# Weights of a six-layer local-attention kernel: loads cut into pieces of 128 KB, each released by a quarter of a step's projections

## Chip, cores and metric

The kernel runs on the 8 cores of one Trainium2 chip. Each core computes one sequence of the batch with the same program and the same weights; the cores don't talk to each other. The metric is the device time of the slowest core in microseconds (us). Each core has a TensorE (PE in the profile), VectorE (DVE), ScalarE (ACT), GpSimd (POOL) and SyncE (SP). In this kernel SyncE issues every transfer between HBM and the on-chip memory.

## What is computed

x has shape (8, 512, 128), float32. It is normalised over its last axis to xn. Two branches read xn, and the result is x + s * silu(f).

- s is one causal attention of a single head of width 128 (q, k, v projections, softmax, output projection and bias).
- f is the outcome of six layers. Each layer is a local attention and a feed-forward part, both behind a token shift, both with a residual:

```python
for i in range(DEPTH):                                   # DEPTH = 6
    x = attn_layer(shift_tokens(x), Wqkv[i], q_scale[i], k_scale[i], Wo[i]) + x
    x = ffn_layer(shift_tokens(x), ln_g[i], ln_b[i], W1[i], b1[i], W2[i], b2[i]) + x
```

`attn_layer` projects 128 channels to q, k and v of 16 heads with 64 columns each, divides q and k by their norms, scales them, turns them by rotary tables, and lets each window of 32 tokens look at itself and at the window before it. `ffn_layer` is a layer norm, a hidden layer of 2 x 341 columns with an exact GELU gate, and an output layer. The weights of one layer are Wqkv (128 x 3072), Wo (1024 x 128), W1 (128 x 682) and W2 (341 x 128).

## The kernel before

**Tiles and steps.** A sequence of 512 tokens is cut into NT = 4 tiles of 128. A step is one tile of one layer, so there are STEPS = 24 steps; step n is tile n % 4 of layer n // 4. Windows reach only backwards, so a tile of the next layer can begin as soon as the same tile of this layer is finished, and the steps follow each other without a break between layers. Five engines work on different stages of different steps at once. Each engine's program is written out by hand as a loop over slots s (-3 to 30) with the same calls in each slot (`for s in SLOTS`); an engine works through its list strictly in order and waits on semaphores. There is no planner.

**The stages of a step n.** TensorE projects the tile to q and k in four quarters of 512 columns, `project(n, 0)` to `project(n, 3)`. Each is three matmuls of 128 x 512, since weights and input are each split into a high and a low part. The last matmul of quarter c raises `projected` to 4 n + c + 1. ScalarE squares, VectorE and GpSimd turn and scale; norms are computed on VectorE (`norms`, a chain of nine small operations). TensorE transposes q and k (`transpose_qk`), multiplies them window by window (`scores`, 128 small matmuls a step), and shifts them by the maxima. The probabilities are transposed (`transpose_p`) and mixed with the input rows (`mix`); `values` multiplies the mixed rows by the value weights (in `wvo_sb`, 32 matmuls of 128 x 128), `attend` by the output weights (in `wvo_sb` too). After that come layer norm and feed-forward part with the weights in `wf_sb` (`affine`, `hidden`, `gelu`, `gated_values`, `ffn_out`), and `layer_output` writes the next layer's input and raises `xs_ready`.

In TensorE's slot s the order is, cut to what matters here: `project(s - 2, 3)`, the transposes of k for step s - 3, `mix(s - 4, 0)`, `scores(s - 3, ...)`, `values(s - 4, ...)`, `attend(s - 4, ...)`, `project(s - 1, 0)`, `project(s - 1, 1)`, the transposes of q for step s - 2, `project(s - 1, 2)`, `transpose_p(s - 3, ...)`.

**The weights and their loads** (all in the `sync` block, L315 to L372):

- The q and k weights of a layer come in WCH = 4 chunks of 512 columns (256 KB each) into `wst`, which has two buffers (`load_split`, L317). ScalarE rounds a chunk to `w_hi` (`split_high`, L490, operation on L497), GpSimd subtracts to get `w_lo` (`split_low`, L397, operation on L402) and raises `w_lo_ready`. A chunk numbered g = 4 layer + c may be loaded once chunk g - 2 has been split. In the loop, chunk s % 4 of layer s // 4 + 1 is loaded in slot s and split in the place of step s (`next_weights_high`, between `square(n, 2)` and `square(n, 3)`; `next_weights_low`, behind `turn(n, 0)`).
- The value and output weights of a layer are one load of 1 MB into `wvo_sb`, W1, W2 and the vectors one load of 537.5 KB into `wf_sb`; both have two buffers, by layer (`load_output`, L324; `load_ffn`, L337). Layer 0's are issued in slot 1, layer L's in slot 4 (L - 1) + 3. From layer 2 on the first waits for `attended` and the second for `xs_ready` of the last step that used the buffer.
- `load_rotary` (L330) broadcasts 1 KB to 128 partitions (128 KB) for the rotary factors of a layer; `aw` (256.5 KB) holds the weights of the single causal attention.

SyncE has no other work than these loads and the four stores of the result at the end. Its list is in order too: a load whose wait isn't met holds up all loads behind it. `project(n, 0)` of step 0 comes after `xs_lo` of step 0 (VectorE, L931), this after `xs_hi` (ScalarE, L633), and on ScalarE `xs_hi` stands behind the high splits of all four chunks of layer 0.

Of the kernel before, what the change touches and what calls it, by code (L numbers as in the profile page):

```python
# [22 lines left out]
NT = T // P  # L23
# [14 lines left out]
WF = 2 * F + NCH * C + NVEC  # L38

# [15 lines left out]
WCH = 4  # L55

# [93 lines left out]
def build(nc, x, wqk, wvo, wf, qsc, tabs, masks, eyes, eyes_b, aw, out):  # L150
    with ExitStack() as ctx:
# [164 lines left out]
        def _(sp):  # L316
            def load_split(layer, c):  # L317

                g = WCH * layer + c
                if g >= 2:  # L320
                    sp.wait_ge(w_lo_ready.sem, g - 1)
                sp.dma_start(wst[:, g % 2], wqk[layer, :, 512 * c:512 * c + 512]).then_inc(s_wst[g % 2], 16)

            def load_output(layer):  # L324

                if layer >= 2:
                    sp.wait_ge(attended.sem, attended.of((layer - 1) * NT - 1, 1))
                sp.dma_start(wvo_sb[:, layer % 2], wvo[layer]).then_inc(s_wvo[layer % 2], 16)
# [8 lines left out]
            def load_ffn(layer):  # L337

                if layer >= 2:
                    sp.wait_ge(xs_ready.sem, xs_ready.of((layer - 1) * NT - 1, 2))  # L340
                sp.dma_start(wf_sb[:, layer % 2], wf[layer]).then_inc(s_wf[layer % 2], 16)
# [3 lines left out]
            load_split(0, 0)  # L345
            load_split(0, 1)
            sp.dma_start(tab_sb[:], tabs).then_inc(s_tabs, 16)
            load_rotary(0)
            load_split(0, 2)
            load_split(0, 3)  # L350
            sp.dma_start(mask_sb[:], masks).then_inc(s_masks, 16)
            sp.dma_start(eye_b[:], eyes_b).then_inc(s_masks, 16)
            load_rotary(1)
            for s in SLOTS:
                for layer, c in weight_chunks(s):
                    load_split(layer, c)
                if s >= 0 and s % NT == 0 and s // NT + 2 < DEPTH:
                    load_rotary(s // NT + 2)
                if s == 1:
                    load_output(0)  # L360
                    load_ffn(0)
                if s >= 0 and s % NT == 3 and s // NT + 1 < DEPTH:
                    load_output(s // NT + 1)
                    load_ffn(s // NT + 1)
                if s == NT:
                    sp.dma_start(aw_sb[:], aw).then_inc(s_aw, 16)
# [122 lines left out]
        def _(act):  # L489
            def split_high(layer, c):  # L490

                g = WCH * layer + c
                act.wait_ge(s_wst[g % 2], 16 * (g // 2 + 1))
# [96 lines left out]
            def gelu(n, j):  # L590
# [3 lines left out]
                if j == 0:  # L594
                    act.wait_ge(s_wf[n // NT % 2], 16 * (n // NT // 2 + 1))
# [149 lines left out]
        def _(dve):  # L745
# [149 lines left out]
            def affine(n):  # L895
# [3 lines left out]
                dve.wait_ge(s_wf[n // NT % 2], 16 * (n // NT // 2 + 1))  # L899
# [158 lines left out]
        def _(pe):  # L1058
# [116 lines left out]
            def values(n, j):  # L1175
# [5 lines left out]
                pe.wait_ge(s_wvo[n // NT % 2], 16 * (n // NT // 2 + 1))  # L1181
# [243 lines left out]
```

## Time and profile before

| | |
|---|---|
| time, median of 3 runs | 521.69 us (521.24 to 521.76) |
| profiled execution, its own time | 521.69 us |
| its span, slowest core (core 0) | 519.6 us |
| spans of the eight cores | 515.0 to 519.6 us |
| TensorE busy | 457.4 us (88%) |
| VectorE, ScalarE, GpSimd busy | 415.0, 393.9, 368.2 us |
| chain that ended last | TensorE 68%, VectorE 11%, issue 10%, ScalarE 5% |
| data moved by the 16 DMA engines | 19.53 MB, mean 38 GB/s |
| of it the queue of SyncE's loads | 18.48 MB, 12.3% of the engines' time |
| instruction blocks (queue q8) | 53 packets, 0.87 MB |

The span runs from the first to the last instruction on a core; the profiled execution's own time is the span and what lies around it. Start times in a row are us from the span's start. "Busy" for TensorE means that a matmul was in the pipeline. "Issue" in the chain is time in which an engine waited for nothing that the profile shows. PEclk is the granted clock of TensorE, 1.00 for 2.4 GHz and 0.50 for 1.2 GHz. A name such as `ring<-mixed,wvo_sb` says what an operation writes and reads; L1060 is the one line on which all matmuls are issued, so matmuls are told apart by their tiles.

### The profile page before, as it was taken

Reading aid. Unit: us, or ns where it says so; the run is one execution under the profiler, and the core shown is the slowest. Engines: PE = TensorE matmul, PEld = TensorE weight load, DVE = VectorE, ACT = ScalarE, POOL = GpSimd, SP = SyncE. Lnnn points to the kernel's source line nnn. Section 1 sums busy time; section 2 is a strip of 40 time slices with the busy share of each in tenths; the row PEclk is TensorE's granted clock in tenths of the full one; section 3 lists DMA queues with packets and bytes.
Section 4 is the critical chain, followed back from the end, with each engine's and each line's share of the span. In section 5 each row is a group of like instructions: output and inputs, shape, how many; then the busy total and the mean of one; then the engine's idle time right before and its main releaser. Section 6 shows DMA issues by size and latency. Waiting matters only on the chain.

```text
span 519.6 us, 16421 instructions; the slowest of 8 cores (515.0 to 519.6 us)
## 1 busy us (share of the span) xinstructions
PE 457.4 (88%) x6478; PEld 382.9 (74%) x6502; DVE 415.0 (80%) x859; ACT 393.9 (76%) x753; POOL 368.2 (71%) x239
## 2 busy tenths in 40 slices
PE   3454799999999999999999999999999999999864
PEld 3243687788887878877888877887888788777754
DVE  2668789989989988999998899889898878764323
ACT  2433667988987988897898888889889878967643
POOL 4777868987788787788778789778876877751000
PEclk9997889999999999999999999999999999999865
DMA  5805200002130002200002200002100000000000
GB/s 173 196 24 145 53 1 23 23 3 57 49 93 3 23 21 85 74 25 0 23 23 82 64 23 23 2 26 81 44 1 3 3 2 3 3 0 3 2 1 21
DMA packets 7563, 19.53 MB, mean 38 GB/s; under 512 B 960, under 2 KB 2368, under 8 KB 6720
## 3 DMA queue, kind: packets, MB, share of 16 engines
q1 hardware_dynamic: 7488, 18.48, 12.3%
q8 instruction: 53, 0.87, 0.7%
q14 instruction: 22, 0.18, 0.1%
HBM read 18.21 MB, written 0.26 MB: 36 GB/s over the span
## 4 chain that ended last, share of the span: by engine, by line
PE 68%; DVE 11%; issue 10%; ACT 5%; POOL 4%; DMA 1%; SPq 0%; POOLq 0%; ACTq 0%; DVEq 0%
PE ring L1060 35%; PE pj L1060 14%; PE sc L1060 10%; PE ring L1093 4%; PE ring L1144 4%; ACT kT L521 3%; DVE t L308 2%; PE ring L1154 1%; DMA wst<-wqk_dram 1%; DVE norm_p L754 1%; DVE norm_a L752 1%; POOL t L445 1%; POOL t L425 1%; DVE xs_lo L931 1%; DVE norm_v L797 1%
## 5 line engine op out<-in xcount | busy, mean ns | idle before, releaser
L425 POOL TENSOR_TENSOR t<-t 128x1024 f32<-128x1024 f32 x48 | 113.7, 2368 | 25.1 <-DVE t L783 24.3
L445 POOL TENSOR_TENSOR t<-t,norm_r 128x1024 f32<-128x1024 f32 x48 | 91.4, 1906 | 41.3 <-DVE norm_r L763 41.3
L507 ACT ACTIVATE sq<-pj 128x512 f32<-128x512 f32 x96 | 58.2, 606 | 64.3 <-PE pj L1060 64.2
L783 DVE TENSOR_TENSOR t<-pj,rot 128x512 f32<-128x512 f32 x96 | 65.6, 684 | 17.6 <-ACT sq L507 16.3
L1060 PE MATMUL pj<-w_hi,xs_hi 128*128 128x512 f32 x96 | 46.8, 487 | 24.2 <-DVE xs_lo L931 15.5
L308 POOL TENSOR_TENSOR t<-raw,rot 128x512 f32<-128x512 f32 x48 | 61.5, 1280 | 2.4 <-ACT raw L516 2.4
L455 POOL TENSOR_TENSOR pn<-e,den 128x1024 f32<-128x1024 f32 x24 | 45.7, 1906 | 17.3 <-DVE den L850 17.3
L521 ACT ACTIVATE mixed<-ring 128x512 f32<-128x512 f32 x96 | 52.7, 613 | 3.2 <-PE ring L1060 3.2
L797 DVE TENSOR_REDUCE norm_v<-sq 128x32 f32<-128x2048 f32 x24 | 54.6, 2277 | 0.4 <-ACT sq L507 0.4
L1060 PE MATMUL ring<-mixed,wvo_sb 128*64 128x128 f32 x768 | 54.5, 285 | 0.0
L1093 PE MATMUL ring<-eye,t 128*128 128x128 f32 x384 | 54.2, 279 | 0.0
L1093 PEld LDWEIGHTS ring<-eye,t 128*128 128x128 f32 x384 | 46.4, 144 | 3.9 <-issue 0.6
L1060 PE MATMUL ring<-la,wf_sb 128*128 128x128 f32 (+1 forms) x288 | 46.5, 301 | 1.0 <-DVE la L904 1.0
L1060 PEld LDWEIGHTS ring<-values_sb,wvo_sb 128*128 128x128 f32 x384 | 46.2, 192 | 1.0
L1060 PEld LDWEIGHTS ring<-mixed,wvo_sb 128*64 128x64 f32 x768 | 42.6, 140 | 5.9 <-issue 1.2
L1060 PE MATMUL ring<-values_sb,wvo_sb 128*128 128x128 f32 x384 | 46.8, 275 | 0.0
L1060 PEld LDWEIGHTS pj<-w_hi,xs_hi 128*128 128x128 f32 x96 | 19.5, 203 | 33.4 <-DVE xs_lo L931 12.6
L1060 PEld LDWEIGHTS sc<-kT,qT 64*32 64x32 f32 x3072 | 31.4, 105 | 16.2 <-issue 16.1
L1060 PEld LDWEIGHTS ring<-la,wf_sb 128*128 128x128 f32 (+1 forms) x288 | 35.7, 187 | 7.8 <-DVE la L904 1.2
L1060 PE MATMUL sc<-kT,qT 64*32 64x64 f32 x3072 | 39.1, 224 | 2.4 <-issue 2.4
L1060 PE MATMUL pj<-w_hi,xs_lo 128*128 128x512 f32 x96 | 40.1, 417 | 0.0
L1060 PE MATMUL pj<-w_lo,xs_hi 128*128 128x512 f32 x96 | 39.9, 416 | 0.0
(125 smaller groups left out, 1138.2 us busy)
## 6 DMA issues: line engine op xcount, KB each, us to landing
wst<-wqk_dram SPq DMA_DIRECT2D x24, 256.0 KB, 3.4
wvo_sb<-wvo_dram SPq DMA_DIRECT2D x6, 1024.0 KB, 5.9
wf_sb<-wf_dram SPq DMA_DIRECT2D x6, 537.5 KB, 4.7
qsc_sb<-qsc_dram SPq DMA_DIRECT2D x6, 128.0 KB, 4.9
tab_sb<-tabs_dram SPq DMA_DIRECT2D x1, 512.0 KB, 6.7
mask_sb<-masks_dram SPq DMA_DIRECT2D x1, 384.0 KB, 3.5
aw_sb<-aw_dram SPq DMA_DIRECT2D x1, 256.5 KB, 4.9
x_sb<-x_dram SPq DMA_DIRECT2D x1, 256.0 KB, 2.9
```

Of the source, the lines that this page charges most:

```text
L308: return engine.tensor_tensor(t2[:, g, h:h + 512].rearrange("p (h s d) -> p h s d", h=heads, s=2), src.rearrange("p (h s d) -> p h s d", h ...
L425: nc.gpsimd.tensor_tensor(v, v, t2[:, g, :], ALU.add).then_inc(joined.sem, 1)
L445: nc.gpsimd.tensor_tensor(v, v, norm_r[:, g * H:g * H + H].unsqueeze(2).to_broadcast([P, H, D]), ALU.mult).then_inc(normed.sem, 1)
L455: nc.gpsimd.tensor_tensor(pn[:], e[:], den[:].unsqueeze(2).to_broadcast([P, H, 2 * W]), ALU.mult).then_inc(probs_ready.sem, 1)
L507: nc.scalar.activation(sq[:, c // 2, h:h + 512], pj[c % 2][:], ACT.Square).then_inc(squared.sem, 1)
L521: nc.scalar.activation(dst, src, ACT.Copy).then_inc(sig.sem, 1)
L752: return nc.vector.tensor_tensor(a, y, y, ALU.mult)
L783: last = nc.vector.tensor_tensor(t1[:, n % 2, g, h:h + 512].rearrange("p (h d) -> p h d", h=heads), bank[:].rearrange("p (h d) -> p h d", ...
L797: nc.vector.tensor_reduce(out=norm_v[:], in_=sq[:].rearrange("p g (h d) -> p (g h) d", h=H), op=ALU.add, axis=AX_X).then_inc(reduced.sem, 1)
L1060: return nc.tensor.matmul(to, lhsT, rhs, start=start, stop=stop, skip_group_check=True)
L1093: last = nc.tensor.transpose(bank[:, P * k:P * k + P], t1[:, n % 2, g, c:c + P], eye[:])
L1144: last = nc.tensor.transpose(bank[:, P * k:P * k + P], pn[:].rearrange("p h k -> p (h k)")[:, c:c + P], eye[:])
```

## The change

Three things are changed, all in the SyncE program; the waits of the other engines for the weights only count more (a chunk now raises its semaphore by 32, the output weights by 8 x 16, the feed-forward weights by 4 x 16).

- A chunk of `wst` is loaded as two halves of 256 columns (128 KB each), wvo as 8 pieces of 128 KB, wf as 4 pieces of 134 KB.
- In the loop every load is behind `projected` of its step: `load_pieces(s, c)` waits until quarter c of step s is projected. Behind quarters 0 and 2 come the halves of the next step's chunk, behind quarter 1 of a layer's first step the rotary row of layer + 2, behind each quarter one piece of wvo (two steps from the layer's last step on) or wf (the step after), behind quarter 3 of step 4 `aw`. Layer 0's 12 pieces of wvo and wf come three behind each quarter of step 0.
- Ahead of the loop chunk 0 of layer 1 is issued as well.

```diff
+WVO = HD + PAIRS * C
+WVO_PIECES, WF_PIECES = 8, 4
+LATE = NT - 1
...
-            def load_split(layer, c):
-
-                g = WCH * layer + c
-                if g >= 2:
+            def load_split(layer, c, half):
+
+                g, cols = WCH * layer + c, slice(256 * half, 256 * half + 256)
+                if g >= 2 and half == 0:
                     sp.wait_ge(w_lo_ready.sem, g - 1)
-                sp.dma_start(wst[:, g % 2], wqk[layer, :, 512 * c:512 * c + 512]).then_inc(s_wst[g % 2], 16)
-
-            def load_output(layer):
-
-                if layer >= 2:
+                sp.dma_start(wst[:, g % 2, cols], wqk[layer, :, 512 * c + 256 * half:512 * c + 256 * half + 256]).then_inc(s_wst[g % 2], 16)
+
+            def load_output(layer, k):
+
+                if layer >= 2 and k == 0:
                     sp.wait_ge(attended.sem, attended.of((layer - 1) * NT - 1, 1))
-                sp.dma_start(wvo_sb[:, layer % 2], wvo[layer]).then_inc(s_wvo[layer % 2], 16)
+                cols = slice(WVO * k // WVO_PIECES, WVO * (k + 1) // WVO_PIECES)
+                sp.dma_start(wvo_sb[:, layer % 2, cols], wvo[layer, :, cols]).then_inc(s_wvo[layer % 2], 16)
...
-            def load_ffn(layer):
-
-                if layer >= 2:
+            def load_ffn(layer, k):
+
+                if layer >= 2 and k == 0:
                     sp.wait_ge(xs_ready.sem, xs_ready.of((layer - 1) * NT - 1, 2))
-                sp.dma_start(wf_sb[:, layer % 2], wf[layer]).then_inc(s_wf[layer % 2], 16)
+                cols = slice(WF * k // WF_PIECES, WF * (k + 1) // WF_PIECES)
+                sp.dma_start(wf_sb[:, layer % 2, cols], wf[layer, :, cols]).then_inc(s_wf[layer % 2], 16)
+
+            def load_pieces(s, c):
+
+                if not valid(s):
+                    return
+                sp.wait_ge(projected.sem, projected.of(s, c + 1))
+                layer = s // NT + 1
+                if (s + 1) // NT + 1 < DEPTH and c % 2 == 0:
+                    load_split((s + 1) // NT + 1, (s + 1) % NT, c // 2)
+                if c == 1 and s % NT == 0 and layer + 1 < DEPTH:
+                    load_rotary(layer + 1)
+                if s < 2:
+                    for k in range(3 * c, 3 * c + 3) if s == 0 else ():
+                        load_output(0, k) if k < WVO_PIECES else load_ffn(0, k - WVO_PIECES)
+                elif s >= LATE:
+                    layer, k = (s - LATE) // NT + 1, (s - LATE) % NT * 4 + c
+                    if layer < DEPTH and k < WVO_PIECES:
+                        load_output(layer, k)
+                    elif layer < DEPTH and k < WVO_PIECES + WF_PIECES:
+                        load_ffn(layer, k - WVO_PIECES)
+                if s == NT and c == 3:
+                    sp.dma_start(aw_sb[:], aw).then_inc(s_aw, 16)
...
-            load_split(0, 0)
-            load_split(0, 1)
+            for c in range(2):
+                for half in range(2):
+                    load_split(0, c, half)
...
-            load_split(0, 2)
-            load_split(0, 3)
+            for c in range(2, WCH):
+                for half in range(2):
+                    load_split(0, c, half)
...
+            for half in range(2):
+                load_split(1, 0, half)
             for s in SLOTS:
-                for layer, c in weight_chunks(s):
-                    load_split(layer, c)
-                if s >= 0 and s % NT == 0 and s // NT + 2 < DEPTH:
-                    load_rotary(s // NT + 2)
-                if s == 1:
-                    load_output(0)
-                    load_ffn(0)
-                if s >= 0 and s % NT == 3 and s // NT + 1 < DEPTH:
-                    load_output(s // NT + 1)
-                    load_ffn(s // NT + 1)
-                if s == NT:
-                    sp.dma_start(aw_sb[:], aw).then_inc(s_aw, 16)
+                for c in range(4):
+                    load_pieces(s, c)
```

## Rows read from the trace of the kernel before

**Rows 1.** Cores: us from first to last instruction, mean granted TensorE clock.

```profile
core 0: 519.6 us, clock 0.964
...
core 3: 517.9 us, clock 0.965
```

**Rows 2.** Timeline, VectorE's affine step, 114 to 135 (start us, us).

```profile
115.35 0.41 DVE L904 TENSOR_SCALAR la<-ring,wf_sb 128x128 f32<-128x128 f32 x1
...
133.49 0.41 DVE L904 TENSOR_SCALAR la<-ring,wf_sb 128x128 f32<-128x128 f32 x1
```

**Rows 3.** Timeline of SyncE's issues (start us, us).

```profile
58.74 0.33 SPq L322 DMA_DIRECT2D wst<-wqk_dram  x1
...
59.58 0.43 SPq L366 DMA_DIRECT2D aw_sb<-aw_dram  x1
...
126.51 0.33 SPq L328 DMA_DIRECT2D wvo_sb<-wvo_dram  x1
```

**Rows 4.** Waits of SyncE's queue: us in total, times, longest us.

```profile
SPq L322 <- POOL w_lo L402: 246.6, 19, 19.2
```

**Rows 5.** Chain of waits, core 0, 60 to 78 (start us, us, what).

```profile
61.66 2.36 issue
...
64.74 3.41 PE ring L1060 x32
```

**Rows 6.** Chain of waits, core 3, the same place.

```profile
61.69 1.53 issue
...
63.94 1.90 PE ring L1060 x32
```

**Rows 7.** Busy us (instructions) per engine, granted clock, DMA share, GB/s; core 0.

```profile
63.00:64.00 1.00, 0.00 (x0) 0.00 (x0) 0.00 (x0) 0.00 (x0) 1.00 (x1) 1.00 0.20 69
...
65.00:66.00 1.00, 1.00 (x13) 1.00 (x10) 1.00 (x2) 0.00 (x0) 0.34 (x1) 0.50 0.08 16
```

**Rows 8.** DMA queues, 61.5 to 61.75: packets, MB, share of 16 engines.

```profile
q8 instruction: 1, 0.02, 23.8%
```

**Rows 9.** DMA queues, 135 to 137, all queues and the instruction queue.

```profile
DMA packets 1, 0.02 MB, mean 8 GB/s; under 512 B 0, under 2 KB 0, under 8 KB 0
...
q8 instruction: 1, 0.02, 2.7%
```

**Rows 10.** Chain of waits, core 0, one steady step.

```profile
126.92 1.40 PE pj L1060 x6
...
131.68 0.80 PE pj L1060 x3
...
135.65 0.76 PE sc L1060 x33
```

**Rows 11.** Timeline of TensorE on core 3, 340 to 343.

```profile
341.76 0.87 PE L1060 MATMUL ring<-mixed,wvo_sb 128*64 128x128 f32 x10 [0.49 <-issue]
```

**Rows 12.** Chain of waits, core 0, the same place of two steps.

```profile
269.04 2.91 PE ring L1060 x38
...
343.01 3.30 PE ring L1060 x38
```

**Rows 13.** Instructions on `wst`: issues of the chunks, and their landing.

```profile
L322 SPq DMA_DIRECT2D wst<-wqk_dram x24: 327/328/432, 1.6 to 338.7; - x24
...
DMA to landing us min/median/max: 2.9/3.4/7.0
```

**Rows 14.** Timeline of GpSimd, 62 to 72.

```profile
67.54 1.90 POOL L445 TENSOR_TENSOR t<-t,norm_r 128x1024 f32<-128x1024 f32 x1 [2.20 <-DVE norm_r L763]
```

**Rows 15.** Timeline of all engines, the start.

```profile
1.65 0.90 SPq L322 DMA_DIRECT2D wst<-wqk_dram  x2
...
7.48 2.94 SPq L322 DMA_DIRECT2D wst<-wqk_dram  x2
...
13.72 0.63 ACT L497 ACTIVATE w_hi<-wst 128x512 fp32r<-128x512 f32 x1 [2.48 <-DMA wst<-wqk_dram]
...
16.23 0.77 PE L1060 MATMUL pj<-w_hi,xs_hi 128*128 128x512 f32 x1 [4.02 <-DVE xs_lo L931]
```

More of the change, by code:

```diff
@@ L492, in split_high @@
                 g = WCH * layer + c
-                act.wait_ge(s_wst[g % 2], 16 * (g // 2 + 1))
+                act.wait_ge(s_wst[g % 2], 32 * (g // 2 + 1))
                 if layer >= 2:
@@ L594, in gelu @@
                 if j == 0:
-                    act.wait_ge(s_wf[n // NT % 2], 16 * (n // NT // 2 + 1))
+                    act.wait_ge(s_wf[n // NT % 2], 16 * WF_PIECES * (n // NT // 2 + 1))
                     act.wait_ge(ring_filled, filled(("GATE", n, 0)))
@@ L897, in affine @@
                     return
-                dve.wait_ge(s_wf[n // NT % 2], 16 * (n // NT // 2 + 1))
+                dve.wait_ge(s_wf[n // NT % 2], 16 * WF_PIECES * (n // NT // 2 + 1))
                 dve.wait_ge(xhat_ready.sem, xhat_ready.of(n, 1))
@@ L1180, in values @@
                 pe.wait_ge(mixed_ready.sem, mixed_ready.of(n, WPT))
-                pe.wait_ge(s_wvo[n // NT % 2], 16 * (n // NT // 2 + 1))
+                pe.wait_ge(s_wvo[n // NT % 2], 16 * WVO_PIECES * (n // NT // 2 + 1))
                 bank = job("U", n, j)
```

## Prediction

> **What bounds the kernel now.** I read the cores first, then the chain of waits by stretches, then the DMA queue's own waits. The eight cores compute the same program, each on its own sequence; core 0 is the slowest with 519.6 us and core 3 has 517.9 [rows 1]. The profiled execution took 521.69 us, so 2.1 us lie around core 0's span; the median of the runs shown is 521.69 too, so the sum needs no correction. In the steady stretch a step, from one row of VectorE's affine step to the next, lasts 133.49 - 115.35 = 18.14 us [rows 2], although the 1 MB load of wvo is issued in the middle of exactly that step, at 126.51 [rows 3]. So a large load as such costs a steady step nothing. SyncE spends 246.6 us in 19 waits for the low halves of the weights [rows 4]: the queue is ahead of its work and waits for buffers.
>
> What loads do cost must be in the places that differ from this pattern, and there are two. **The stall at 61.66**: in the middle of the second step's scores TensorE stops for 2.36 us with no releaser, goes on at 64.02, and then needs 3.41 us for 32 matmuls (mixed by wvo) [rows 5]. Core 3 has the same stop at the same place of the scores, 1.53 us long, and needs 1.90 us for the same 32 [rows 6]. The difference of 1.5 us is the clock: on core 0 it was granted in full while TensorE stood still, and is 0.50 (1.2 GHz) from 65 on [rows 7]. What was TensorE waiting for? Its next block of instructions: one packet of the instruction queue (0.02 MB) starts between 61.5 and 61.75 and takes 0.95 us (23.8% of 16 engines over 0.25 us) [rows 8], and TensorE goes on some 1.5 us after it. That packet lies inside a burst of data: from 58.74 to 59.58 SyncE issued three loads, a chunk (256 KB), a rotary row (128 KB) and aw (256 KB) [rows 3], 640 KB in all. Between 135 and 137 there is such a packet too, with no data packet beside it [rows 9], and the chain goes on with the scores at 135.65 without a gap [rows 10]. **The stretch at 341**: core 3 stops 0.49 us among the matmuls with mixed [rows 11], and on core 0 the 38 matmuls of that place take 3.30 us in place of the 2.91 of another step [rows 12]; the last 256 KB chunk had been issued at 338.7 [rows 13].
>
> **The change part by part.** Loads are now released by `projected`, which TensorE raises at the end of each quarter of a step's projections, and not by the low split on GpSimd.
>
> Where they land. In a steady step the quarters end at about 127.6, 128.3, 130.7 and 132.5 (the first two are the six matmuls from 126.92, the last the three from 131.68) and the scores begin at 135.65 [rows 10]. A 256 KB chunk lands in 2.9 us at least and 3.4 in the median [rows 13]. Half as many bytes alone in the queue should not need more than 2.9: the last piece is down by 135.4. Before, the chunk was issued around the first scores (58.74 [rows 3] against 61.66 [rows 5]). Bytes thus leave the stretch of short matmuls, in which TensorE uses up its instructions fastest, and go to one of long matmuls. No new wait is late: a chunk's second half is issued a step less a quarter before ScalarE splits it (some 15 us against 3 to 5 for the landing), wvo and wf come two steps or more before their use. What stands behind the new waits on SyncE are only other loads and, after all steps, the output; the older waits (low split, attended, xs_ready, rot_ready) were met a step before. Cost 0; if that cover failed, the landing of one piece, at most 2.9 us, would show per layer.
>
> The stall. Around 58 to 65, between one step's last quarter and the next one's first, nothing is issued any more: aw moves behind step 4, the rotary row to its second quarter, the chunk's halves behind quarters one and three. So the block is fetched on free engines. Bounds: nothing left of the stall, or all of the 2.36. The nearest row is the quiet fetch [rows 9], with no gap; but this one falls inside the scores, so I leave 0.3 us: -2.1 on core 0, -1.2 on core 3. The clock: at 1.53 us of standing still core 3 kept its pace [rows 6], so at 0.3 core 0 should: -1.5, and -0.1 for the rest of the slow stretch. Both ends: 0 and -1.6. What is late next: GpSimd's multiplication by the norms waits 2.20 us for VectorE there [rows 14], and VectorE is busy until about 63 with work that doesn't hang on the stall, so the maxima can begin only some 0.6 us after the scores would end. I give 0.4 of the gain back (bounds 0 and 1.5).
>
> The 341 stretch: -0.3 on core 0 and -0.5 on core 3, between 0 and that.
>
> wvo and wf of layer 1 (1.5 MB) move from the second step's start to steps 3 to 5. By the steady step that such a load left as it was [rows 2, 3] this is worth 0; the bounds are -0.4 and 0.4 (one issue).
>
> The start. The first projection begins at 16.23 because of this chain: chunks 0 and 1 are issued from 1.65; the third chunk's issue waits for the low split and goes out at 7.48, the fourth right after the second low split (the row's 2.94 us span both issues); it is split at 13.72, behind it xs_hi and xs_lo stand in the queues [rows 15]. An issue takes 0.45 us (0.90 for two). Each chunk is now two, so its last byte is asked for 0.45 later, and half as many bytes follow. Once for chunk 0 and 1 (hidden partly behind x's 256 KB, which are still moving) and once for chunk 3: bounds -0.3 (the smaller second half lands earlier by more than the issue) and +1.4 (three issues in full). I take +0.4, about one issue, since the bytes asked for ahead hide the rest.
>
> The Trainium skill's page DMA: Bandwidth & Descriptors, section Bandwidth, advises to batch transfers to 1 MiB or more, and its fit (for transfers issued from GpSimd) gives 2.3 us for 128 KB and 2.6 for 256 KB: an estimate of +0.45 - 0.3 = +0.15 us for the one chunk that counts, in place of my 0.4, and a sum of 518.9. The rule speaks against the change, but only where a transfer is waited for; the steady rows show none.
>
> **Sum.** Core 0: 519.6 - 2.1 - 1.6 + 0.4 - 0.3 + 0.4 = 516.4. Core 3: 517.9 - 1.2 + 0.4 - 0.5 + 0.4 = 517.0, which is then the slowest. With the 2.1 us around it: **519.1 us**, 2.6 us or 0.5% faster. All at the good ends, core 3 gives 517.9 - 1.53 - 0.5 - 0.3 = 515.6, or 517.7; TensorE's clock in the last steps, which differs from core to core, may take another 0.5.
>
> **Rivals.** (1) *The stall stays, since the fetch is late of itself.* TensorE runs through a block in the scores so fast that even a free engine can't bring the next in time. For it: the stop is at the same instruction on both cores shown. Against it: its length differs, 1.53 and 2.36, though the program is the same, and the quiet fetch costs nothing. Time: 521.7 + 0.4 - 0.3 = 521.8. A result of this kind also follows if a DMA engine serves the two queues in turn, so that the fetch waits for a small part of a load whatever its size. The Trainium skill says that it does (DMA: Bandwidth & Descriptors, Queues, rings and completion order: turn by turn, a packet at a time); here the packet starts 2.8 to 3.0 us after the chunk's issue [rows 3, 8], about as long as a whole chunk takes to land [rows 13]. That speaks for a wait behind the whole chunk, but no row tells when the block was asked for.
>
> (2) *The stall goes, the gain doesn't.* VectorE and GpSimd were the true pace of those two steps, or the clock falls anyway. Then some 1 us is left of 3.7: 521.7 - 1.0 - 0.3 + 0.4 = 520.8. For it: the wait for norms [rows 14]. Against it: core 3 ends those 32 matmuls at 65.84 and core 0 at 68.15 with the same work on VectorE [rows 5, 6].
>
> (3) *Slower: the pieces meet other fetches.* Loads come four times a step now, and a fetch that starts in the projections and is needed early in the scores would be put behind one. It decides from the point where a piece is still moving at the first score, which needs a landing of over 3.1 us behind the last quarter (135.65 - 132.5), as chunks in the start have (up to 7.0 [rows 13]). Price: each such stop costs like the one at 61.66, 2.4 us; with two of them 519.1 + 4.8 = 523.9. Against it: pieces of 128 KB, alone in the queue.
>
> **How the numbers follow.** Forecast 0.60, rival 1 0.15, rival 2 0.12, rival 3 0.13. No change is within 0.2% (1.04 us), what a measurement of this kernel can tell: 520.65 to 522.73. The forecast itself runs from 517.2 to 521.0 and gives nearly all of its chance to faster; rival 2 is split between faster and the same, rival 1 is the same with a little slower: faster 0.65, same 0.20, slower 0.15. The range of 8 in 10 takes in rivals 1 and 2 and leaves out rival 3: 517.2 to 522.1.
>
> **What would show it.** Right: no gap before 64 in TensorE's scores on any core; that packet of the instruction queue with no data beside it; 32 matmuls with mixed in 1.9 us everywhere; the first projection at 16 to 17; steady steps of 18.15; core spans closer together. Wrong: the gap is there without data (rival 1); the gap is gone and the matmuls with mixed wait for ScalarE or VectorE (rival 2); new idle time without a releaser in any steady step (rival 3); ScalarE's first splits over 1 us later.

## The result and the profile after

The changed kernel takes 519.68 us (median of 12 runs, 517.93 to 521.12) against 521.82 for the kernel before on the same occasion (12 runs): a ratio of 0.9955, 95% interval 0.9942 to 0.9968. Some executions of every kernel fall into a slower state (one of these 12 before, with 559.49 us), and the ratios leave them out. A second comparison, made later with the experiments, gives 518.43 against 521.16: 0.9953 (0.9938 to 0.9968). The change is worth 0.45%, 2.1 us by the one comparison and 2.7 by the other. It isn't the slowest core alone that gains: over all cores of the second comparison's executions the mean span is 514.7 us against 516.9. The profiled execution took 520.23 us, 2.1 more than the span of its slowest core.

The cores (us from first to last instruction, mean granted clock); the slowest is another one than before [rows 1]:

```profile
core 0: 513.9 us, clock 0.974
core 1: 518.1 us, clock 0.974
...
core 3: 515.5 us, clock 0.979
```

The page, by DMA queue (packets, MB, share of 16 engines) and by transfer (KB each, median us from issue to landing):

```profile
q1 hardware_dynamic: 19584, 18.48, 13.5%
q8 instruction: 53, 0.87, 0.7%
...
wst<-wqk_dram SPq DMA_DIRECT2D x48, 128.0 KB, 2.3
...
qsc_sb<-qsc_dram SPq DMA_DIRECT2D x6, 128.0 KB, 4.6
```

The same 18.48 MB now take 13.5% of the engines' time where they took 12.3%, in more and smaller packets; the steady steps below don't show it. A half chunk lands in 2.3 us.

SyncE's issues on core 0 (start us, us). The first row spans two halves of a chunk, issued at 50.73 and at 54.51; the second half is down by 56.84, and between 54.9 and 68.1 nothing goes out:

```profile
50.73 4.10 SPq L325 DMA_DIRECT2D wst<-wqk_dram  x2
...
68.10 0.33 SPq L325 DMA_DIRECT2D wst<-wqk_dram  x1
68.48 0.90 SPq L332 DMA_DIRECT2D wvo_sb<-wvo_dram  x2
```

The DMA queues from 58.5 to 60.5 on core 0 (packets, MB, share): the instruction packet, which begins at 59.18, is alone, where three loads stood beside it [rows 3, 8].

```profile
DMA packets 1, 0.02 MB, mean 8 GB/s; under 512 B 0, under 2 KB 0, under 8 KB 0
...
q8 instruction: 1, 0.02, 4.2%
```

The chain of waits on core 0 (start us, us, what), the stretch of [rows 5]:

```profile
60.23 0.66 PE sc L1081 x45
60.89 0.98 issue
61.87 0.72 PE sc L1081 x45
62.59 1.90 PE ring L1081 x32
```

The stop is still there, behind the same 45 recorded matmuls of the scores, but is 0.98 us long and not 2.36, and the 32 matmuls with mixed take 1.90 us and not 3.41. The windows say why (busy us per engine, granted clock, DMA share, GB/s; compare [rows 7]): TensorE stands still in a single microsecond and the clock stays at 1.00.

```profile
61.00:62.00 1.00, 0.13 (x16) 0.13 (x23) 1.00 (x2) 0.40 (x2) 0.49 (x1) 1.00 0.00 0
...
65.00:66.00 1.00, 1.00 (x11) 1.00 (x10) 0.86 (x6) 1.00 (x2) 0.00 (x0) 1.00 0.00 0
```

GpSimd's wait for the norms, 2.20 us before [rows 14], is 1.49:

```profile
66.05 1.91 POOL L466 TENSOR_TENSOR t<-t,norm_r 128x1024 f32<-128x1024 f32 x1 [1.49 <-DVE norm_r L784]
```

A steady step is as long as before (VectorE's affine step, 111.56 - 93.37 = 18.19 us; [rows 2] gave 18.14):

```profile
93.37 0.41 DVE L925 TENSOR_SCALAR la<-ring,wf_sb 128x128 f32<-128x128 f32 x1
111.56 0.41 DVE L925 TENSOR_SCALAR la<-ring,wf_sb 128x128 f32<-128x128 f32 x1
```

The stretch at 341 on core 3 has kept a part of its gap, 0.23 us for 0.49 [rows 11]:

```profile
340.94 0.87 PE L1081 MATMUL ring<-mixed,wvo_sb 128*64 128x128 f32 x10 [0.23 <-issue]
```

And the start on core 1, now the slowest: the fourth chunk is split at 16.66 (13.72 on core 0 before, [rows 15]), the first projection begins at 18.92.

```profile
16.66 0.63 ACT L518 ACTIVATE w_hi<-wst 128x512 fp32r<-128x512 f32 x1 [1.94 <-DMA wst<-wqk_dram]
...
18.92 0.77 PE L1081 MATMUL pj<-w_hi,xs_hi 128*128 128x512 f32 x1 [5.17 <-DVE xs_lo L952]
```

Read on all eight cores, the mean time from the first projection to VectorE's first affine step fell from 59.8 to 57.5 us. That is 2.3 us: 1.1 less stop (1.98 to 0.92), and the clock, which fell behind the stop on six cores and now on none. What a fall costs can be read inside the kernel before: from TensorE's restart to the first affine step the six cores with a fall took 13.65 us in the mean, the other two 12.05, so 1.6 each and 6/8 x 1.6 = 1.2 in the mean of the eight. From the first to the last affine step the mean is 421.6 before and 422.1 after.

### The profile page after: what moved, and what is told of

Its sections match the earlier page's. It is cut to its first block, busy times and chain, and to the rows that moved or that the text cites. A ratio compares the mean times of both kernels' runs of the same rounds, so it can differ in the third digit from the quotient of the medians.

```text
span 518.1 us, 16564 instructions; the slowest of 8 cores (513.6 to 518.1 us)
## 1 busy us (share of the span) xinstructions
PE 454.4 (88%) x6502; PEld 378.6 (73%) x6502; DVE 414.3 (80%) x859; ACT 393.0 (76%) x753; POOL 367.9 (71%) x239
## 3 DMA queue, kind: packets, MB, share of 16 engines
q1 hardware_dynamic: 19584, 18.48, 13.5%
## 4 chain that ended last, share of the span: by engine, by line
PE 70%; DVE 11%; issue 9%; ACT 5%; POOL 2%; DMA 1%; SPq 0%; ACTq 0%; POOLq 0%; DVEq 0%
PE ring L1081 36%; PE pj L1081 14%; PE sc L1081 10%; PE ring L1114 4%; PE ring L1165 4%; ACT kT L542 3%; DVE t L311 2%; DMA wst<-wqk_dram 1%; PE ring L1175 1%; DVE norm_p L775 1%; DVE norm_a L773 1%; DVE norm_v L818 1%; DVE den L864 1%; DVE xs_lo L952 1%; POOL t L466 1%
## 5 line engine op out<-in xcount | busy, mean ns | idle before, releaser
L528 ACT ACTIVATE sq<-pj 128x512 f32<-128x512 f32 x96 | 58.3, 607 | 63.5 <-PE pj L1081 63.5
L311 POOL TENSOR_TENSOR t<-raw,rot 128x512 f32<-128x512 f32 x48 | 61.4, 1279 | 2.4 <-ACT raw L537 2.4
L1114 PE MATMUL ring<-eye,t 128*128 128x128 f32 x384 | 52.8, 274 | 0.0
L1081 PE MATMUL ring<-mixed,wvo_sb 128*64 128x128 f32 x768 | 52.4, 279 | 0.0
L1081 PEld LDWEIGHTS ring<-mixed,wvo_sb 128*64 128x64 f32 x768 | 41.1, 136 | 5.5 <-issue 0.8
L1081 PE MATMUL ring<-pT_hi,x_hi 64*128 64x256 f32 x192 | 33.6, 336 | 7.2 <-ACT kT L542 6.7
```

Of the source, the lines that this page charges most:

```text
L311: return engine.tensor_tensor(t2[:, g, h:h + 512].rearrange("p (h s d) -> p h s d", h=heads, s=2), src.rearrange("p (h s d) -> p h s d", h ...
L528: nc.scalar.activation(sq[:, c // 2, h:h + 512], pj[c % 2][:], ACT.Square).then_inc(squared.sem, 1)
L1081: return nc.tensor.matmul(to, lhsT, rhs, start=start, stop=stop, skip_group_check=True)
L1114: last = nc.tensor.transpose(bank[:, P * k:P * k + P], t1[:, n % 2, g, c:c + P], eye[:])
```

## The experiments

The table is from each kernel's profiled execution: the stop in the second step's scores (mean of 8 cores, and from to), the cores on which the clock fell to 0.50 behind it, the first projection (mean), the time from there to VectorE's first affine step (mean), and the ratio of the timed runs to those of the kernel before on the same occasion. The stop and the times are means over cores, while the ratio goes by the slowest core, so the two need not move together.

| kernel | stop, us | falls | first proj. | to affine | ratio (95%) |
|---|---|---|---|---|---|
| before | 1.98 (1.52-2.36) | 6 | 16.5 | 59.8 | 1 |
| the change | 0.92 (0.71-1.26) | 0 | 17.4 | 57.5 | 0.9955 (0.9942-0.9968) |
| f1, the same again | 0.95 (0.70-1.26) | 0 | 16.9 | 57.7 | 0.9953 (0.9938-0.9968) |
| e1, layer 0's chunks whole | 0.78 (0.44-0.99) | 0 | 16.7 | 57.5 | 0.9947 (0.9933-0.9960) |
| f2, the same as e1 | 0.81 (0.44-0.99) | 0 | 16.9 | 57.4 | 0.9950 (0.9931-0.9968) |
| e2, pieces, issued as before | 1.50 (0.99-2.35) | 1 | 16.7 | 58.3 | 0.9995 (0.9972-1.0019) |
| e3, whole, behind projections | 0.81 (0.70-1.26) | 0 | 16.9 | 57.7 | 0.9961 (0.9948-0.9974) |
| e4, row and aw back in the burst | 2.98 (2.09-4.54) | 8 | 16.5 | 61.4 | 1.0043 (1.0024-1.0061) |
| e6, before, row and aw moved | 1.77 (1.52-1.82) | 8 | 16.4 | 60.5 | 0.9992 (0.9977-1.0007) |
| e5, before + 64 instructions | none there | 0 | 16.8 | 58.5 | 0.9995 (0.9978-1.0012) |
| f4, before + 128 | 1.84 (0.26-2.74), later | 0 | 16.6 | 58.8 | 1.0028 (1.0006-1.0050) |
| e7, e1 + 64 | none there | 0 | 16.6 | 57.2 | 0.9942 (0.9925-0.9960) |
| e8, e1 + 128 | 0.26-0.53, later | 0 | 17.0 | 57.0 | 0.9949 (0.9926-0.9973) |
| f3, e3 + 128 | 0.26-0.60, later | 0 | 17.5 | 57.3 | 0.9948 (0.9929-0.9966) |

### Size against time of release

**e2_pieces_old_release**: the pieces of the change, issued where the kernel before issues its loads.

```diff
-                for c in range(4):
-                    load_pieces(s, c)
+                for layer, c in weight_chunks(s):
+                    for half in range(2):
+                        load_split(layer, c, half)
...
+                    for k in range(WVO_PIECES):
+                        load_output(layer, k)
```

> Size alone: every load is cut as in the changed kernel (chunks in halves, wvo in 8, wf in 4 pieces), but issued where the kernel before issued it, all pieces of a load one behind the other. Theory A (what counts is which data is in flight when TensorE asks for its next block of instructions, not the size of a load): the stop in the second step's scores stays at 1.5 to 2.4 us, the clock falls behind it on the cores with more than 1.8 us, and the halves at the start cost 0.8 us: ratio 1.000 to 1.003. Rival (the fetch gets in between small loads): stop of 0.7 to 1.0 us, ratio 0.995.

**e3_whole_new_release**: the converse, whole loads (256 KB to 1 MB), each behind a quarter's projections (against the changed kernel).

```diff
-                if (s + 1) // NT + 1 < DEPTH and c % 2 == 0:
-                    load_split((s + 1) // NT + 1, (s + 1) % NT, c // 2)
+                if (s + 1) // NT + 1 < DEPTH and c == 0:
+                    load_split((s + 1) // NT + 1, (s + 1) % NT)
...
+                if s % NT == 3 and c == 0 and s // NT + 1 < DEPTH:
+                    load_output(s // NT + 1)
```

> Release alone: loads of 256 KB to 1 MB as in the kernel before, issued behind the quarters of the projections (chunk behind quarter 0, rotary behind 1, wvo behind quarter 0 of a layer's last step, wf behind quarter 0 two steps on, layer 0's wvo and wf in step 0, aw behind quarter 3 of step 4). Theory A: stop of 0.7 to 1.0 us in the second step's scores, no fall of the clock, start as before: ratio 0.992 to 0.994, as good as or better than the changed kernel. Rival (the pieces are what matters; a 1 MB load behind the projections reaches into the next scores and stops TensorE there): new stops in the steps with wvo, ratio 0.998 or more.

e3 keeps the gain (0.9961, less than the 0.992 to 0.994 expected, though the stop and the clock are as theory A had them) and e2 loses it (0.9995; the intervals of the two overlap only between 0.9972 and 0.9974). In e3's chain on core 0 the stop is 0.70 us:

```profile
62.80 0.70 issue
```

In e2 the halves, the row and aw go out at the old place (SyncE's issues on core 4), and the stop there is 2.35 (chain); it is the core that ended last, and the only one on which the clock fell.

```profile
59.19 0.80 SPq L325 DMA_DIRECT2D wst<-wqk_dram  x2
60.03 0.54 SPq L338 DMA_DIRECT2D qsc_sb<-qsc_dram  x1
60.62 0.43 SPq L373 DMA_DIRECT2D aw_sb<-aw_dram  x1
```

```profile
62.12 2.35 issue
```

So of the two things that the change does, it is the release that brings the time. The smaller size at the old place does shorten the stop in the mean (1.98 to 1.50, with 0.99 to 2.35 where 1.5 to 2.4 were expected), and the time to the first affine step (59.8 to 58.3), but no gain in the time can be told. The timed runs say where it goes: the mean span of all cores is 516.5 us against 517.0 before, but the slowest core lies 2.8 us above that mean in place of 2.5. That single cores with a long stop do this, as core 4 in the profiled execution, fits; it wasn't tried by itself.

### The burst alone

**e4_burst_back**: the change, with only the rotary row (128 KB) and aw (256 KB) issued where they stood before.

```diff
-                if c == 1 and s % NT == 0 and layer + 1 < DEPTH:
+                if c == 1 and s % NT == 0 and layer + 1 < DEPTH and s != NT:
...
-                if s == NT and c == 3:
+                if s == 2 and c == 3:
+                    sp.wait_ge(w_lo_ready.sem, 7)
+                    load_rotary(3)
                     sp.dma_start(aw_sb[:], aw).then_inc(s_aw, 16)
```

> The changed kernel, but the rotary row of layer 3 and aw (128 and 256 KB) are issued where the kernel before issued them, as the second step's scores begin (when chunk 6 has been split). Theory A: the stop grows again from 0.7-1.3 to 1.3-2.4 us, and on the cores where it passes 1.8 us the granted clock falls to 0.50 behind it: 0.6 to 3 us slower than the changed kernel, ratio 0.997 to 1.001. Rival (the fetch is late of itself, the data beside it doesn't matter): stop and time as in the changed kernel, 0.9955.

**e6_two_moved**: the kernel before, with only these two issued one slot later, so that the 256 KB chunk stays alone.

```diff
-                if s >= 0 and s % NT == 0 and s // NT + 2 < DEPTH:
+                if s >= 0 and s % NT == 0 and s // NT + 2 < DEPTH and s != NT:
...
-                if s == NT:
+                if s == NT + 1:
+                    load_rotary(3)
                     sp.dma_start(aw_sb[:], aw).then_inc(s_aw, 16)
```

> The kernel before with two loads moved: the rotary row of layer 3 and aw are issued one slot later, behind the next chunk, so that the 256 KB chunk alone is in flight as the second step's scores begin. Theory A: the stop shrinks from 1.5-2.4 to 1.0-1.8 us and the clock stays at 1.00 on most cores or all; a good half of the change's gain, ratio 0.996 to 0.998. Rival (a chunk alone delays the fetch as much as 640 KB do): ratio 1.000.

Both missed. e4 is slower than the kernel before. Its stops are 2.09 to 2.37 us on five cores and 3.46, 4.54 and 4.54 on three, and the clock falls on all eight. On core 3 the issues, and the chain:

```profile
58.54 0.33 SPq L338 DMA_DIRECT2D qsc_sb<-qsc_dram  x1
58.92 0.48 SPq L370 DMA_DIRECT2D aw_sb<-aw_dram  x1
```

```profile
61.45 4.54 issue
65.99 0.97 PE sc L1083 x47
66.96 3.61 PE ring L1083 x32
```

The loads' queue there from 58 to 63.4, in which there is no packet of TensorE's queue, and from 63.25 to 63.5, in which it begins (packets, MB, share):

```profile
q1 hardware_dynamic: 157, 0.17, 27.2%
```

```profile
q8 instruction: 1, 0.02, 25.6%
```

In 5.4 us 0.17 MB were moved, by engines that were busy a quarter of the time: the row, spread over all partitions, is slow to land (a median of 4.6 us to landing after and 4.9 in e4, half a chunk 2.3 and 2.5), and the instruction packet comes after it. In e6, where only the chunk is ahead of it, the stops are 1.80 to 1.82 on seven cores, hardly better than with all three (1.98 in the mean), and the clock falls behind them on all eight cores. On core 0, issue and chain:

```profile
59.18 0.33 SPq L322 DMA_DIRECT2D wst<-wqk_dram  x1
```

```profile
62.10 1.82 issue
63.92 0.72 PE sc L1061 x45
64.64 3.11 PE ring L1061 x32
```

This speaks for a delay by what is issued first, not by the sum of the burst. In e6 the packet starts 2.2 to 2.5 us after the chunk's issue on every core, in the kernel before 2.1 to 3.1; in e4 2.6 to 3.0 us after the row's on six cores, 4.0 and 4.9 on two. Those two are the cores on which the row itself took longest to land (4.8 and 5.6 us, against 3.3 to 3.9 on the others). The same holds in all four kernels with loads issued just ahead (the kernel before, e2, e4, e6; 32 cores): the packet begins between 1.3 us before and 0.2 us after the landing of the load that was issued first. In e2 that is a half chunk, down in 2.1 to 2.7 us where the whole one of the kernel before takes 2.7 to 3.3, which fits the shorter stops there. TensorE then goes on 1.2 to 1.6 us after the packet's end, behind every stop of 0.6 us and more in the first two steps of all these kernels. That also tells where core 0's stop of 3.46 us in e4 comes from. Its packet begins only 2.6 us behind the row, but takes 2.55 us itself (79.7% of 16 engines over 0.2 us, from 59.9 to 60.1), where it takes 0.9 us on the neighbouring core:

```profile
q8 instruction: 1, 0.02, 79.7%
```

Why the row lands so differently from core to core is open.

### Moving the border

**e5_fill64** and **f4_before_fill128**: the kernel before with 16 or 32 matmuls of one column more at its start (64 or 128 instructions), which move every later border between two instruction blocks to an earlier point of the program. (A block is what one packet of the instruction queue brings, 0.02 MB; a border is where one block ends and the next begins.) **e7_e1_fill64**, **e8_e1_fill128** and **f3_whole_fill128** do the same to e1 and e3.

```diff
+            for _ in range(16):
+                mm(ring[3][0:1, 0:1], avg[:, 0:1], avg[:, 0:1])
```

> The kernel before, all loads as they were, with 16 float32 matmuls of one column (64 instructions, result unused) put into TensorE's program in the idle time ahead of the first projection. They shift every border between blocks of 256 instructions by 64, so the border that lay inside the second step's scores lies ahead of the place where TensorE runs fast. Theory A (the stop is the wait for a block of instructions): no stop of over 0.5 us in the second step's scores, no fall of the clock at 62 to 65, ratio 0.992 to 0.995 although no load was touched; a new stop elsewhere would show as idle time without a releaser. Rival (the stop is something else at this place, such as the loads' writes or a queue): stop of 1.5 to 2.4 us at the same place, ratio 1.000.

In e5 the stop in the second step's scores is gone on all cores, as theory A had it, but the time isn't better (0.9995): a new stop stands in the first step's scores. TensorE on core 7 (idle time before the row in brackets), SyncE's issues there, and, of core 4, TensorE and the packet of its queue from 38 to 40:

```profile
48.30 0.43 PE L1060 MATMUL sc<-kT,qT 64*32 64x64 f32 x6 [5.00 <-issue]
```

```profile
40.99 0.33 SPq L322 DMA_DIRECT2D wst<-wqk_dram  x1
41.36 0.43 SPq L328 DMA_DIRECT2D wvo_sb<-wvo_dram  x1
41.83 0.43 SPq L341 DMA_DIRECT2D wf_sb<-wf_dram  x1
```

```profile
41.94 1.49 PE L1060 MATMUL sc<-kT,qT 64*32 64x64 f32 x128
```

```profile
q8 instruction: 1, 0.02, 3.0%
```

On core 7 the packet begins at 46.0, 5 us after the first of these loads (1.8 MB in all), and TensorE stands for 5.00 us; six cores stop, for 2.46 to 6.96. On cores 1 and 4 the packet begins at 37.5 and 38.6, 1.8 and 2.5 us ahead of the first load, and there is no stop; on all six others it begins 2.5 us or more behind that load. So within one execution of one program the stop is there where the packet comes behind the loads. The loads are not all of it, though: e7 below has the same border with no load beside the packet, and stops of 1.4 to 1.8 us. In the time the new stops cost what the old one did. Here too the slowest core stands apart: over the timed runs the mean span of all cores is 515.7 us against 517.1 before, but the slowest lies 3.4 us above that mean in place of 2.5.

The clock of core 7 is 0.50 from 48 on, but that is not the stop's doing. A slow stretch of some 7 us or more that begins between 43 and 51 stands on every core of every kernel here, with and without a stop ahead of it, as on core 7 of the kernel before (the window from 46 to 47):

```profile
46.00:47.00 1.00, 0.00 (x0) 0.00 (x0) 1.00 (x1) 0.00 (x0) 1.00 (x1) 0.50 0.06 12
```

> The changed kernel with whole chunks at the start (e1) and the 64 added instructions of e5. Theory A (what is left of the stop, 0.7 to 1.2 us, is the fetch's own time, which no release of loads removes): the rest of the stop goes, 0.7 to 1.2 us faster than e1, ratio 0.992 to 0.994, about as e5. Rival (the rest is not the fetch): as e1, 0.9947 or above.

> As e7 with 32 matmuls (128 instructions) in place of 16. Theory A: the stop depends on where the borders fall and on nothing else of the added work; at 128 the border behind lies in the matmuls with mixed of the second step, where a stop of up to 1 us may come back, so a time between e7 and e1. Rival (the added matmuls help by keeping TensorE active): at least as fast as e7.

> Whole loads behind the projections (e3) with the 128 added instructions of e8. Theory A (neither size nor the remaining place of the borders matters any more once no fetch is late): the first projection to the first affine step in about 57.0 us, against 57.7 in e3, ratio 0.993 to 0.995. Rival (a load of 1 MB behind the projections stops TensorE somewhere): a gap without a releaser in a step with wvo.

e7 misses its expectation, by which the rest of the stop would go. It has stops of 1.4 to 1.8 us in the first step's scores on seven cores, though on core 0 the data are down by 39.9 and the packet begins at 41.3: a rest like the one of the change, and longer. On the eighth, core 2, the packet begins 21.9 us behind the first projection and not 24.3 to 25.1 as on the seven, while a half chunk is still on its way, and there is no stop; on cores 1 and 4 of e5 it was 21.2. So a core that gets its packet early is spared with loads beside it or without, and what makes it early is open. e8 and f3 have only short stops, among the matmuls with mixed (TensorE on core 0 of e8):

```profile
63.65 1.22 PE L1086 MATMUL ring<-mixed,wvo_sb 128*64 128x128 f32 x17 [0.28 <-issue]
```

All three lie at 0.994 to 0.995, within the intervals of the change, so e8's rival (the added matmuls help as such) is not told from theory A. The time to the first affine step fell another 0.3 to 0.6 us, which the spread of such runs hides.

> The kernel before, no load touched, with 128 added instructions in TensorE's idle time at the start. With 64 the stop had only moved to the first step's scores, where 1.5 MB are in flight. With 128 no border lies in the first or second step's scores behind a fetch asked for in them. Theory A: no stop over 0.5 us, clock kept, first projection to first affine step 57 us in place of 59.8, ratio 0.993 to 0.995: the whole gain of the change with no load moved. Rival (the loads' place itself is worth something, by writes or by what the other engines do): 0.997 or more.

Missed. The same 640 KB are in flight when the block of the new border is wanted, and on core 1 it stops TensorE for 2.74 us:

```profile
65.61 1.22 PE L1060 MATMUL ring<-mixed,wvo_sb 128*64 128x128 f32 x17 [2.74 <-issue]
```

and yet the clock stays at 1.00 (windows of the same core):

```profile
64.00:65.00 1.00, 0.00 (x0) 0.00 (x0) 0.97 (x2) 0.00 (x0) 0.88 (x1) 1.00 0.31 103
...
66.00:67.00 1.00, 1.00 (x17) 0.83 (x14) 0.25 (x2) 1.00 (x3) 0.64 (x1) 1.00 0.06 16
```

So a border moved by hand only finds the next burst; what the release does holds wherever the border falls (e7, e8, f3). f4 is slower than the kernel before, though its profiled execution is not (spans of 518.4 us at most against 519.6). Over the timed runs its cores are as fast in the mean (516.8 us against 516.9) but lie farther apart, the slowest 3.8 us above the mean in place of 2.2. What sets them apart is not shown.

### The start

**e1_start_whole**: the change, with layer 0's four chunks loaded whole. **f1_changed_again** and **f2_start_whole_again** are the change and e1 once more, side by side on one chip.

```diff
             for c in range(2):
-                for half in range(2):
-                    load_split(0, c, half)
+                load_whole(0, c)
```

> The changed kernel, but the four chunks of layer 0, ahead of the loop, are loaded whole (256 KB) again. Theory A (the halves at the start cost issues and landings on the way to the first projection, 0.8 us in the mean of the cores and some 1.7 us on the slowest): first projections back to 15.0 to 17.4, time 0.8 to 1.7 us under the changed kernel, ratio to before about 0.993. Theory B (the late start of the changed kernel's slowest cores is chance, the size of a load at the start means nothing): first projections as scattered as before, time as the changed kernel's, ratio 0.9955. Both: stop in the second step's scores 0.7 to 1.3 us, clock 1.00 behind it.

> The changed kernel once more, on the same chip as the next run, to size the halves at the start. Theory A' (the start scatters by chance, by which core gets its first chunks when): first projections between 15 and 19 us in both, times within 0.5 us of each other. Theory B' (the halves cost the 0.8 us by which the mean first projection of the changed kernel's first profile was late): this one slower by 0.8 to 1.7 us.

> e1 once more (whole chunks at the start), beside the changed kernel. Theory A': as the run before within 0.5 us, ratio about 0.995. Theory B': 0.8 to 1.7 us faster than it.

The first comparison, on two occasions, favoured e1 (518.46 against 519.68, and first projections at 16.7 against 17.4). Side by side it is 518.78 (e1) against 518.43 (the change), with the first projection at 16.9 in both. Over the four kernels with halves at the start (the change, e2, e4, f1) it is 16.8 in the mean, and over the ten with whole chunks too. The halves cost nothing that these runs can show; a single core varies by over 4 us (14.4 to 19.0), more than the whole change is worth.

## Why the prediction was right, and where not

The forecast of 519.1 us stands against 519.68 and, later, 518.43. The sign was right, and so was the mechanism in the main: a block of instructions that comes sooner, and a clock that no longer falls. How much of the stop would be left, what is given back, and the 341 stretch were mis-sized, and that the sum is close owes something to their cancelling. Its steps:

**The stop: right in kind, mis-sized in what is left.** It shrank because no data are in flight (e2 against e3, and e4). But I left 0.3 us and 0.92 are left in the mean: a block fetched on free engines is late too at this place. I had read the quiet fetch [rows 9], with no gap behind it, as the nearest row; why that one is in time and this one is not, no row here shows. The packet begins at 59.18 on core 0 and TensorE goes on at 61.87, some 2.7 us later (2.4 in the kernel before), while in the stretch ahead of the scores it needs only 1.7 us to reach the border. So rival 1 (late of itself) was right for about half of the stop: the mean went from 1.98 to 0.92, not to 0.3.

The Trainium skill's page Runtime: NRT & Kernel Launch, section Instruction fetch mechanics, describes blocks of 16 KiB or 256 instructions that a sequencer fetches over its own queue, a cost mostly hidden. The trace agrees with the size (53 packets with 0.87 MB) and, at these places, not with the hiding (stops of 0.4 to 7 us). The Trainium skill's page DMA: Bandwidth & Descriptors, section Queues, rings and completion order, says that a DMA engine serves its queues turn by turn, a packet at a time, which I had weighed under rival 1. By that the size of a load would not count. What the runs show is a longer stop behind one chunk of 256 KB (1.77 us in e6 against 0.92) and a packet that begins when the first load is nearly down or just down, be it a half chunk, a chunk or the row. The same 1.8 MB in e5 put it 2.5 to 7.0 us behind, so the sum of the bytes alone doesn't set the delay.

**The clock: right.** -1.6 on core 0; the two groups of cores in the kernel before differ by 1.6 behind the stop, and in the changed kernel no core has the fall, although the stop of 0.7 to 1.26 is longer than the 0.3 from which I had argued it.

**Given back to VectorE: 0.4, not seen.** From TensorE's restart behind the stop to the first affine step the mean is 12.05 us in the changed kernel, what it was before on the two cores that kept their clock, so nothing is given back. The two mistakes, 0.6 us too little left of the stop and 0.4 too much given back, cancelled in part. GpSimd's wait for the norms got shorter by 0.7 with the stop.

Core 0 gained 3.97 us between the first projection and the first affine step (61.46 to 57.49) where my terms gave 3.3: 1.4 in the stop, 1.6 behind it, and 1.0 ahead of it, where the mean of the cores hardly changed (44.6 to 44.5 us). That 1.0 goes with the earlier slow stretch of the clock, which I had left out: on core 0 it lasts from 44.4 to 54.6 before and from 46.9 to 53.7 after. The window from 45 to 46 on core 0, before and after:

```profile
45.00:46.00 1.00, 1.00 (x3) 0.71 (x4) 1.00 (x1) 0.00 (x0) 1.00 (x1) 0.50 0.87 303
```

```profile
45.00:46.00 1.00, 0.31 (x3) 0.07 (x1) 0.90 (x4) 0.93 (x1) 0.44 (x1) 1.00 0.00 0
```

The long form comes and goes with or without the change (core 0 before, core 2 after). Over the nine kernels without added instructions the time from the first projection to the stop is 45.3 us on the 16 cores that have it and 44.5 on the other 56. So this part of core 0's gain is chance.

**The 341 stretch: mis-sized.** -0.3 to -0.5 forecast, the step with it is 0.1 us shorter in the mean of the cores (18.67 to 18.57; a plain step takes 18.15), and core 3 keeps 0.23 of its gap. Again the border itself: in the kernels with added instructions this step takes 18.15 to 18.17 in the mean, with large loads (f4) and small (e8). With 128 added another step, from 391 on core 0 of f4, takes 18.35 to 18.49 in the mean in place of 18.18, in e8 and f3 as well.

**wvo and wf of layer 1: 0, as the steady steps say** (18.19 here), and e3 with their whole loads is no slower.

**The start: +0.4, not shown** (f1, f2). In the profiled execution it looked like twice as much, which the repetition doesn't bear out: core 1, not core 3, ended last, with 518.1 us, a first projection at 18.92 and 19.5 us behind the last affine step. In the sum over core 0 (519.6 to 513.9) the steps are +0.2 at the start, -4.0 to the first affine step, +0.7 to the last and -2.6 behind it (20.5 to 17.9 us); the last is a part that varies from core to core, from 17.9 to 20.5 before and from 17.8 to 19.5 after. That the slowest core gained less than core 0 is therefore no give-back.

**Rivals.** Rival 2 (the stop goes, the gain doesn't) fell with 57.5 for 59.8 us. Rival 3 (pieces meet other fetches) fell as a cost, since the steady steps are as long as before, but its sign shows here and there: a stop of 0.38 us at 246.6 on core 7 of the changed kernel, and in e1 0.48 and 0.77 on two cores in the scores at 98, where the kernel before has none; that the pieces cause them is not shown. Core 6 of e1:

```profile
99.11 1.09 PE L1086 MATMUL sc<-kT,qT 64*32 64x64 f32 x87 [0.77 <-issue]
```

The Trainium skill's rule to batch transfers (DMA: Bandwidth & Descriptors, section Bandwidth) I had weighed against the change. The pieces do take more of the DMA engines' time, 13.5% for 12.3%, and e3 with whole loads is no faster (0.9961 against 0.9955).

## What to carry to other kernels

A stop of TensorE without a releaser that stands at the same instruction on every core was, in this kernel, a border between two instruction blocks: look at what the load queue has in flight when the packet of the instruction queue begins, and above all at the load that was issued first, and issue loads behind a point in the program from which enough time is left, rather than when the buffer happens to come free. The size of the loads mattered little here and their timing made nearly all of the gain, so try moving whole loads first. Adding or removing instructions ahead moves every later border, so compare such stops only between kernels with the same count, or expect them to appear elsewhere.

## What the runs showed that I had not expected

- Standing still alone doesn't settle the clock. In the second step's scores it never fell behind stops of up to 1.26 us, fell behind all of 1.80 and more, and did either in between (1.52 on core 3 of e6: fell; 1.53 on core 3 of the kernel before and 1.54 in e2: not). Among the matmuls with mixed it stayed at full behind 2.74 us (f4). What else decides is open. Core 3 of e6:

```profile
61.00:62.00 1.00, 0.47 (x36) 0.48 (x39) 0.28 (x2) 0.00 (x0) 0.73 (x1) 0.79 0.00 0
62.00:63.00 1.00, 1.00 (x38) 0.83 (x23) 0.49 (x1) 0.00 (x0) 1.00 (x1) 0.50 0.11 25
```

- The rotary row, 128 KB spread to all partitions, takes 4.6 us from issue to landing, twice a half chunk of the same size, and delayed the block on two cores by more than 640 KB with a chunk first did on any (stops of 4.54 against 2.36 us).
- The same border stops the cores of one execution for 0 to 7 us (e5), depending on whether a core's packet begins before or after the loads, and with no load beside it still for 0 to 1.8 us (e7).
